# Query blocks copied by SyncE, key and query in one matmul, weights read from PSUM

### What is the reference?

```python
xn = layernorm(x)                                  # 3125 x 256
qkv = xn @ Wqkv + bqkv                             # q, k: 16 heads x 8; v: 16 heads x 16
s, t = src, dst                                    # 50000 edges
qe = q[s] * SCALE + (edge_attr @ Wq_rpe + bq_rpe)
ke = k[t] + (edge_attr @ Wk_rpe + bk_rpe)          # 18 attributes per edge
compat = einsum('ehd,ehd->eh', qe, ke)
attn = segment_softmax(compat, s)                  # over the edges of one node
x = x + segment_sum(v[t] * attn, s)                # 3125 x 256
x = x + ffn(layernorm(x))                          # 256 -> 1024 -> 256, on selected rows
```

### What was edited?

- SyncE copies, for each pair of tiles (both in one bucket), the bucket's query block from `q_sb` to a buffer `q_pair` in SBUF; TensorE reads `q_pair` at fixed places and no longer loads bucket numbers in registers. SyncE does this behind each load of records.
- Key and query results share a PSUM tensor of two banks; one matmul per tile with 256 columns writes the attribute parts of both. It waits for the product of the batch before.
- The weights' transposes get a bank of their own in tile order, and VectorE multiplies the values by the weights in PSUM. ScalarE still copies them for the denominators. Three banks instead of four hold the sums.
- The order of work in the steps of ScalarE, VectorE and TensorE is changed, and each lag is longer by one batch.
- The empty records at bucket ends are copied from DRAM to DRAM, seen as 16 rows instead of 128.
- Only the first chunk of records is loaded before `attend` begins; the other two and the part ends are loaded by SyncE inside it.

```diff
-                pairs_v = records.rearrange("(t p r) w -> t p (r w)", p=128, r=2)
+                pairs_v = records.rearrange("(t p r) w -> t p (r w)", p=16, r=PAIR // 16)
...
                         sp.dma_start(pairs_v[bass.ds(pair, 1)].rearrange("a p f -> p (a f)"),
-                                     empty[:, 0:2].rearrange("p r w -> p (r w)")).then_inc(prefilled, 16)
+                                     pairs_v[NT // 2 - 1]).then_inc(prefilled, 16)
...
-            for u in range(RING):
-                sp.dma_start(c["rec"][:, u], records_v[u]).then_inc(c["records_in"][u], 16)
+            sp.dma_start(c["rec"][:, 0], records_v[0]).then_inc(c["records_in"][0], 16)
...
+        q_pair = sb("q_pair", [BN, NBATCH, 2, 3, QK], BF16)
+        P_rows, P_max, P_weights = ps("ps_rows"), ps("ps_max"), ps("ps_weights")
+        P_qk = ctx.enter_context(nc.psum_tensor("ps_qk", [128, 1024], F32))
...
-        ADD_LAG, SUM_LAG, WEIGH_LAG = 7, 6, 5
+        ADD_LAG, SUM_LAG, WEIGH_LAG = 8, 7, 6
...
+            def query_blocks(n):
+                for b in range(NBATCH):
+                    B = n * NBATCH + b
+                    if not isinstance(n, int) or n > 0:
+                        sp.wait_ge(q_ready, B - 1)
+                    for k, g in enumerate(buckets(SP_ENGINE, B * BATCH, BATCH)[::2]):
+                        sp.dma_start(q_pair[:, b, k], c["q"][:, bass.ds(g, 1)].rearrange("p a j d -> p (a j) d")).then_inc(q_in[b], 16)
...
                 sp.dma_start(rec[:, u], records_v[bass.ds(n, 1)].rearrange("a p t w -> p (a t) w")).then_inc(records_in[u], 16)
+                query_blocks(n)
...
+                def weigh():
+                    if exists(V):
+                        nc.vector.tensor_tensor(weighted[:, bv % 2, :, :, 0:HEAD_V],
+                                                kv[:, pv, tiles, QK:KV].rearrange("p t (h d) -> p t h d", d=HEAD_V),
+                                                P_weights[:, ...].unsqueeze(3).broadcast_to([128, BATCH, HEADS, HEAD_V]),
+                                                ALU.mult).then_inc(weighted_ready, 1)
-                    nc.vector.tensor_tensor(weighted[:, bv % 2, :, :, 0:HEAD_V],
-                                            kv[:, pv, tiles, QK:KV].rearrange("p t (h d) -> p t h d", d=HEAD_V),
-                                            weights[:, tiles, :].unsqueeze(3).broadcast_to([128, BATCH, HEADS, HEAD_V]), ALU.mult).then_inc(weighted_ready, 1)
...
                     pe.wait_ge(keys_ready, B + 1)
+                    pe.wait_ge(product_ready, B + 1)
+                    for k in range(BATCH):
+                        nc.tensor.matmul(P_qk[:, k * 2 * QK:(k + 1) * 2 * QK], attr_rows[:, bb % 2, k * 128:(k + 1) * 128],
+                                         wstack[:].rearrange("p s d -> p (s d)"), start=k % 2 == 0, stop=False, skip_group_check=True)
                     pe.wait_ge(kv_in[pg * NBATCH + bb], rg * 64 + 64)
-                    for k in range(BATCH):
-                        nc.tensor.matmul(P_k[:, cols], attr_rows[:, bb % 2, cols], wstack[:, 1, :], start=k == 0, stop=False, skip_group_check=True)
...
-                    regs = buckets(PE_ENGINE, B * BATCH, BATCH)
+                    pe.wait_ge(q_in[bb], g * 32 + 32)
...
-                        q = c["q"][:, bass.ds(regs[k], 1)].rearrange("p a j d -> p (a j) d")
-                        nc.tensor.matmul(P_q[:, cols], attr_rows[:, bb % 2, cols], wstack[:, 0, :], start=True, stop=False)
+                        q = q_pair[:, bb, k // 2]
                         for j in range(3):
-                            last = nc.tensor.matmul(P_q[:, cols], node_rows[:, bb % 2, cols], q[:, j], start=False, stop=j == 2)
+                            last = nc.tensor.matmul(side(0)[:, k], node_rows[:, bb % 2, k * 128:(k + 1) * 128], q[:, j],
+                                                    start=False, stop=j == 2, skip_group_check=True)
```

More of the change, by code:

```diff
@@ L353, in place_edges @@
         normed_t = sb("normed_t", [128, 2, BN])
+        wparts = sb("wparts", [AK, 3, 2, QK], BF16)
+        wrest = sb("wrest", [AK, 2, 2, QK])
+        wrpe = sb("wrpe", [AK, 2, QK])
         kv_out = sb("kv_out", [BN, KV])
@@ L709, in attend, with side @@
         weighted = sb("weighted", [128, 2, BATCH, HEADS, VD])
-        P_rows, P_q, P_k, P_max = ps("ps_rows"), ps("ps_q"), ps("ps_k"), ps("ps_max")
+        q_pair = sb("q_pair", [BN, NBATCH, 2, 3, QK], BF16)
+        P_rows, P_max, P_weights = ps("ps_rows"), ps("ps_max"), ps("ps_weights")
+        P_qk = ctx.enter_context(nc.psum_tensor("ps_qk", [128, 1024], F32))
+        def side(which, tiles=slice(0, BATCH)):
+            return P_qk[:].rearrange("p (t s d) -> p t s d", t=BATCH, s=2)[:, tiles, which]
         P_parts = P_rows[0:KS, 0:BATCH * 64].bitcast(BF16)
         P_nodes = P_rows[0:BN, 0:BATCH * 64].bitcast(BF16)
-        P_z = [ps(f"ps_z{k}") for k in range(BATCH)]
+        P_z = [ps(f"ps_z{k}") for k in range(3)]
         records_in, ends_in, weights_spread = c["records_in"], c["ends_in"], c["weights_spread"]
@@ L720, in attend @@
         indices_seen = sem("indices_seen")
+        q_in = [sem(f"q_in{b}") for b in range(NBATCH)]
         kv_in = [sem(f"kv_in{i}") for i in range(RING * NBATCH)]
@@ L768, in batch, with bank @@
             return n * NBATCH + (b + d), n + (b + d) // NBATCH, cyc + q // RING, q % RING, (b + d) % NBATCH
+        def bank(q, b, k):
+            return P_z[(2 * (q * NBATCH + b) + k) % 3][0:BN, 0:ACCW]
         def exists(number, total=TOTAL):
@@ L812, in chunk @@
                 sp.dma_start(rec[:, u], records_v[bass.ds(n, 1)].rearrange("a p t w -> p (a t) w")).then_inc(records_in[u], 16)
+                query_blocks(n)
+            query_blocks(0)
+            sp.dma_start(rec[:, 1], records_v[1]).then_inc(records_in[1], 16)
+            part_v = records.rearrange("(a j s) w -> a j s w", a=1, s=W)
+            with nc.allow_non_contiguous_dma(reason="two words of each part, once"):
+                sp.dma_start(end_row[:], part_v[:, :, 0:W:W - 1, SRC]).then_inc(ends_in, 16)
+            sp.dma_start(rec[:, 2], records_v[2]).then_inc(records_in[2], 16)
+            for n in range(1, RING):
+                query_blocks(n)
             all_chunks(sp, chunk, 1)
@@ L846, in step @@
                 m = n - 1
[L848 to L857, removed]
                 if b == 0 and exists(m, NSC):
@@ L867, in step @@
                     nc.scalar.activation(pen[:], table[:, bass.ds(m, 1)].rearrange("h a t k -> h (a t) k"), ACT.Copy).then_inc(pen_ready, 1)
-                B, g, rg, pg, bb = batch(n, cyc, p, b, 2)
+                B, g, rg, pg, bb = batch(n, cyc, p, b, 1)
                 if exists(B):
-                    act.wait_ge(attr_transposed, B + 1)
+                    act.wait_ge(node_transposed, B + 1)
                     act.wait_ge(q_ready, B + 1)
-                    nc.scalar.activation(attr_rows[:, bb % 2], P_parts[:], ACT.Copy).then_inc(attr_rows_ready, 1)
-                B, g, rg, pg, bb = batch(n, cyc, p, b, 1)
+                    if bb == 0:
+                        if not isinstance(g, int) or g > 0:
+                            act.wait_ge(rescaled, g)
+                        nc.scalar.activation(first_node[:, pg:pg + 1], P_nodes[:, 0:1], ACT.Copy)
+                    nc.scalar.activation(node_rows[:, bb % 2], P_nodes[:], ACT.Copy).then_inc(node_rows_ready, 1)
+                A, ga, ra, pa, ba = batch(n, cyc, p, b, 2)
+                if exists(A):
+                    act.wait_ge(records_in[pa], ra * 16 + 16)
+                    act.wait_ge(sums_ready, A * BATCH + BATCH)
+                    for t in range(BATCH):
+                        last = nc.scalar.activation(distance[:, t], iota[:, 0:BN], ACT.Abs, scale=-1.0, bias=rec[:, pa, ba * BATCH + t, LOW:LOW + 1])
+                    last.then_inc(distance_ready, 1)
+                if b == 2 and exists(m, NSC):
+                    act.wait_ge(weights_transposed, m + 2)
+                    act.wait_ge(den_ready, m * NBATCH + 1)
+                    nc.scalar.activation(weights[:].rearrange("p t h -> p (t h)"), P_weights[:, 0:W], ACT.Copy).then_inc(weights_ready, 1)
+                if exists(A):
+                    act.wait_ge(attr_transposed, A + 1)
+                    if not isinstance(A, int) or A > 1:
+                        act.wait_ge(q_ready, A)
+                    nc.scalar.activation(attr_rows[:, ba % 2], P_parts[:], ACT.Copy).then_inc(attr_rows_ready, 1)
                 if exists(B):
@@ L877, in step @@
                         act.wait_ge(product_ready, B)
[L878 to L896, removed]
+                    nc.scalar.activation(keys[:, bb % 2].rearrange("p (t d) -> p t d", d=QK), side(1), ACT.Copy).then_inc(keys_ready, 1)
+                if exists(A):
+                    act.wait_ge(distance_ready, A + 1)
```

(106 more changed lines are left out.)

15 lines of the change are left out of this document (3 added, 12 removed).

### Where does the old version spend its time?

The page is one execution under the profiler, slowest core; times in us unless marked ns, Lnnn a source line. Parts: engine busy times, 40 slices in busy tenths (PEclk is TensorE's granted clock), DMA queues, the critical chain, the costliest instruction groups (busy, mean ns, idle before and its releaser), DMA issues. The chain is left out here.

```text
span 1486.1 us, 32202 instructions
## 1 busy us (share of the span) xinstructions
PE 1243.7 (84%) x8383; PEld 957.2 (64%) x8384; DVE 1061.2 (71%) x2962; ACT 681.7 (46%) x1738; POOL 873.5 (59%) x858
## 2 busy tenths in 40 slices
PE   6377787877788776389999999999999988489997
PEld 5365666666567655266776777677777765367776
DVE  9465665666556655258788778778788877788993
ACT  0032222222222222377777777777787763233332
POOL 0067777777777777577777777777777761000000
PEclk9975555555555565589999999999999998699999
DMA  9301110111011101555655665665665673401002
GB/s 209 96 25 34 35 35 28 34 35 34 28 34 34 35 28 35 137 162 159 169 157 163 171 164 158 172 170 152 171 171 152 170 123 40 150 5 41 0 0 87
DMA packets 120858, 141.04 MB, mean 95 GB/s; under 512 B 77350, under 2 KB 97910, under 8 KB 120566
## 3 DMA queue, kind: packets, MB, share of 16 engines
q0 software_dynamic: 41216, 100.18, 24.7%
q1 hardware_dynamic: 75870, 36.36, 9.9%
q10 hardware_dynamic: 3736, 4.06, 1.0%
HBM read 117.05 MB, written 23.43 MB: 95 GB/s over the span
## 5 line engine op out<-in xcount | busy, mean ns | idle before, releaser
L827 POOL DMA_INDIRECT kv<-kv_rows,rec x448 | 476.1, 1063 | 158.0 <-issue 137.0
L436 POOL DMA_INDIRECT edge_records<-record,slot x392 | 394.2, 1006 | 136.2 <-issue 128.6
L1091 PE MATMUL ps_z<-weighted,onehot 128*128 128x272 f32 x896 | 240.5, 407 | 0.5 <-DVE weighted L1057 0.5
L1091 PEld LDWEIGHTS ps_z<-weighted,onehot 128*128 128x128 f32 x896 | 161.5, 193 | 32.5 <-issue 4.0
L629 PEld LDWEIGHTS ps_a<-running,low_rows 128*128 128x128 f32 x784 | 148.0, 286 | 33.6 <-issue 33.6
L629 PE MATMUL ps_a<-running,low_rows 128*128 128x25 f32 x784 | 145.9, 345 | 9.5 <-issue 9.4
L854 ACT ACTIVATE distance<-iota_row,rec 128x128 f32<-128x128 f32 x448 | 142.1, 396 | 0.0
L1057 DVE TENSOR_TENSOR weighted<-kv,weights 128x1024 f32<-128x1024 f32 x112 | 136.3, 1217 | 3.9 <-ACT weights L895 3.9
L619 PE MATMUL ps_a<-ident_bf,low_b 128*128 128x128 bf16 x392 | 93.7, 286 | 48.8 <-DVE same_before L541 48.8
L1169 PE MATMUL ps_q<-q_sb,node_rows 128*128 x1344 | 134.2, 223 | 0.0
L1134 PE MATMUL ps_k<-kv,ident 128*128 128x512 f32 x224 | 126.5, 648 | 0.0
(11 more groups left out here) (224 smaller groups left out, 2315.9 us busy)
## 6 DMA issues: line engine op xcount, KB each, us to landing
rec<-edge_records SPq DMA_DIRECT2D x28, 480.0 KB, 5.5
kv<-kv_rows,rec POOLq DMA_INDIRECT x448, 3.2
edge_records<-record,slot POOLq DMA_INDIRECT x392, 2.2
kv_rows<-kv_out SPq DMA_DIRECT2D x25, 192.0 KB
x_sb<-in_x_dram ACTq DMA_DIRECT2D x1, 3072.0 KB
attr_sb<-in_edge_attr_dram SPq DMA_DIRECT2D x1, 2646.0 KB
x_again<-in_x_dram SPq DMA_DIRECT2D x4, 640.0 KB, 4.5
out_dram<-x_again SPq DMA_DIRECT2D x4, 640.0 KB
```

Source lines behind the costliest of these rows:

```text
L436: nc.gpsimd.indirect_dma_start(out=records, out_offset=bass.IndirectOffsetOnAxis(ap=slot[:, u, k:k + 1], axis=0), in_=record[:, u, k, :], ...
L827: nc.gpsimd.indirect_dma_start(out=kv[:, u, t, :], out_offset=None, in_=kv_rows, in_offset=bass.IndirectOffsetOnAxis(ap=rec[:, u, t, DST:D ...
L1091: last = nc.tensor.matmul(P_z[2 * (bz % 2) + k][0:BN, 0:ACCW], onehot[:, pz, bz * BATCH + 2 * k + t], weighted[:, bz % 2, 2 * k + t].rearr ...
```

### How long did it take before?

| | before |
|---|---|
| median of 3 runs | 1491.67 us (1490.93 to 1491.97) |
| profiled execution, its own time | 1488.14 us |
| its span in the profile | 1486.1 us |
| TensorE busy | 1243.7 us (84%) |
| VectorE busy | 1061.2 us (71%) |
| GpSimd busy | 873.5 us (59%) |
| ScalarE busy | 681.7 us (46%) |
| mean granted TensorE clock | 0.823 of full speed |
| records scattered (first to last scatter) | 78.2 to 597.1 us |
| keys and values gathered (first to last gather) | 609.5 to 1231.3 us |

### Did it help?

Run time went down by 0.64%.

The kernel before took 1491.14 us (median of 11 runs, 1485.52 to 1492.71), the changed one 1482.75 us (11 runs, 1475.65 to 1484.96). The ratio is 0.9936, with a 95% interval of 0.9924 to 0.9948: faster by 0.64%, 8.4 us between the medians. The forecast was 1,464 us, three times that gain.

A forecast was written before the change was run, and what follows sets the result against it. It took GpSimd's unbroken gathers, stretched by VectorE's SBUF reads, to bound attending. Gains of 25 us from pace, about 3 from the records load and 1 or 2 from the fill, less 2 or 3, sum to 27: 1,464 us, range 1,443 to 1,486.

The forecast's parts named there:

- the rest of the program: Outside the batch pace: about 3 us gained by the records load, 1 or 2 by the fill, 2 or 3 lost at the end.
- Stretched gathers: In attending, VectorE reading twice from SBUF stretches GpSimd's gathers; reading the weights from PSUM saves 38 us over 448 gathers.
- What the gathers bound: In attending, GpSimd gathers without a pause, 448 gathers in 613 us, with the other engines close below.
- The pace: In attending, VectorE's uneven steps keep a batch near 5.25 us, not 5.1, from 5.47; 112 x 0.22 = 25 us gained.
- The bucket fill: At the filling of bucket ends, the shorter fill gains 1 or 2 us.
- The start of attending: Ahead of the attending stage, loading only a single chunk of records brings about 3 us.
- The end: At the end of attending, the longer pipeline takes back 2 or 3 us.
- The strongest way to the other side: SyncE's records loads wait for query results and batches for the previous product; 0.1 us a batch beyond 5.47 gives 1,503 us.

### Why was the prediction right in direction and wrong in size?

The prediction put the time at 1,464 us, a gain of 27 us; the gain was 8.4 us, so the direction was right. The step that failed most is what it gave the rest of the program: outside the pace of a batch it added up a net gain of 2 us or so (3 at the start, 1 or 2 for the fill, less 2 or 3 at the end), and the traces show a loss of 16 us there. The main cause of what was measured is that the pace of attending went from 5.52 to 5.30 us a batch, 21 us over the 96 batches that run at full pace, and the rest of the program gave most of it back: 4.8 us before the first scatter, 5.5 us while the pipeline fills, 7.4 us while it drains and 1.0 us behind, less 3.1 us won between the stages. That is one trace of each kernel, 5.4 us apart in all.

**Stretched gathers.** It said that a gather that begins inside a VectorE product of two SBUF operands is stretched, and that the operand in PSUM would save 38 us of GpSimd. That was right: the mean gather fell from 1.063 to 0.969 us, 42 us in all, and with that one operand put back in SBUF it was 1.10 us. The Trainium skill states the contention on the page "SBUF — State Buffer", section "Who interferes with whom": a VectorE instruction with two SBUF inputs contends with a GpSimd instruction that reads SBUF. The traces agree: 1.93 us for a gather that began inside such a product, against 0.95 us for one beside a product with an operand in PSUM.

**What the gathers bound.** It said that gathers without a pause bound the stage, with the others close below. That step was half right: a queue that never rests looks like the limit, but TensorE's loop over batches had nearly the same pace, which the gain from shorter gathers hung on. With the PSUM operand alone put into the kernel before, the gathers were as short, 0.967 us, and the kernel was no faster, 1.0045 of the time before: a batch took 5.58 us instead of 5.52, and GpSimd waited 46.8 us for records instead. With the whole change but the product reading its weights from SBUF it was slower too, 1.0091, at 5.59 us a batch, with TensorE waiting for gathers. Two limits stood side by side, and only both together gave 5.30 us. Which of the other parts (copied query blocks, joint matmul, order of work, longer lags) shortened TensorE's loop was not tried apart.

**The pace.** It gave a batch 5.25 us, since VectorE's uneven steps would hold it above what the gathers allow; 5.30 us was measured. That it was VectorE's steps is not shown: TensorE was busy 456 of the 480 us from 700 us, VectorE 399, and TensorE waited 17.1 us for VectorE's additions between 700 and 1100 us. The 0.22 us saved on a batch was right, but was multiplied by 112 batches. It holds for the 96 between the first and the last load in the loop; the others fill and drain the pipeline.

**The bucket fill.** It gave 1 or 2 us of gain for the fill with fewer rows, and that had the wrong sign. As a copy from DRAM to DRAM in 16 rows each DMA took SyncE 0.517 us to issue instead of 0.332 us from SBUF in 128 rows, 25 of them in line ahead of the first scatter. With the old fill put back alone, the kernel took 1475.72 us, 0.9883 of the time before instead of 0.9936; the first scatter came 3.6 us sooner. Fewer rows were taken for a shorter issue, without a row that showed it.

**The start of attending.** It gave 3 us for the single load ahead of the stage. The stage did start 3.1 us sooner after the last scatter, but the stretch from the first gather to the first load in the loop, when 8 batches had their scores, was 5.5 us longer. In the traces the first batches run one after the other, TensorE is busy 7.4 us of the 10 us from 620 us where it had been busy 9.3, and it stays at a granted clock of 0.50 until 650 us, where the kernel before had 1.00 from 630 to 640 us. The trace gives no sign that the joint matmul's wait for the product of the batch before is the reason: it shows once in all, 0.3 us. TensorE waited for ScalarE instead, between 609 and 700 us: 5.4 us for the keys to be copied out of the shared PSUM tensor ahead of the query matmuls, and 5.3 us for the copy of the one-hot rows ahead of the next transposes, where the kernel before shows 3.5 us ahead of the query matmuls. Whether these waits are the whole 5.5 us was not tried, nor was moving the other loads back.

**The end.** It gave a loss of 2 or 3 us for the longer pipeline; 7.4 us was measured, but only 1.1 us in the run with the old fill (74.4 us against 73.3), which is the same program from there on. Part lies in a load of records that lands late behind gathers that all read one row (18.4 us in the changed kernel, 14.3 before). Giving the empty records different rows took 0.6% off both kernels, and the distance between them went from 8.4 to 10.4 us, within the intervals, so this explains little of the missing gain; how much the extra batch of lag costs stays open.

**The strongest way to the other side.** SyncE's query copies were feared to hold up the loads of records, with 1,503 us. They didn't: each load was issued at most 0.40 us after the score that it follows, before at most 0.38 us. The other half of that fear, a wait of each batch for the product before it, shows as the 0.3 us named above. Reversing the two in SyncE's queue showed how tight that queue is: 1624.64 us, as the query copies then reached TensorE too late.

### What carries over to other kernels?

An engine without a pause in the middle of a stage is a limit, but not proof that it is the only one. Before you take its saving as the gain, look at whether the consumer's loop has any slack at the pace that you forecast; if not, both must be shortened, and a part tried alone may even lose. A saving per turn holds only for the turns at full pace, so add up the filling and draining of the pipeline apart. And give a term in front of the first critical instruction, however small, its own measured row: a serial line of 25 DMAs turned 0.19 us each into almost 5 us.

### What did the runs show of the hardware?

- A VectorE product of two SBUF operands stretched an indirect DMA of GpSimd only where the gather began inside it. One that began 0.11 us inside took 1.93 us instead of 0.95. In the kernel before, between 700 and 1180 us, the 80 gathers that began inside took 1.41 us on average, the 23 that began up to 0.3 us ahead of it 0.94 or 0.95 us. With one operand in PSUM, the 83 that began inside took 0.95 us on average.
- VectorE's scans stretched gathers too: of the 91 gathers of the kernel before in that window that took over 1.05 us, 28 began inside a scan, and so did all 26 that were left after the change.
- Gathers whose 128 indices all name one DRAM row can slow a load beside them: one of 480 KB landed in 14.3 us in the kernel before and in 18.4 us in the changed one, and in at most 5.8 us in the kernel before with different rows. Padding that names different rows took 0.6% off the whole kernel, about as much as this whole change.
- Issuing a DMA from DRAM to DRAM in 16 rows took SyncE 0.517 us, one from SBUF to DRAM in 128 rows 0.332 us, for the same 60 KB. Source and rows changed together, so which of them costs is open.
